# A decoder block's two attention layers: the weighted products of two steps joined, in steps 12 and 15

**Trace summary.** One profiled execution on the slowest core, in us unless ns is written; L12 is line 12 of the kernel. 1 busy time (PEld: TensorE's weight loads), 2 busy tenths in 40 slices (PEclk: granted clock), 3 DMA queues, 4 the chain that ended last, 5 costly groups with the idle time before them and its releaser, 6 DMA issues.

```text
span 240.4 us, 3593 instructions; the slowest of 8 cores (238.1 to 240.4 us)
## 1 busy us (share of the span) xinstructions
PE 229.9 (96%) x1174; PEld 144.1 (60%) x1174; DVE 188.5 (78%) x267; ACT 146.3 (61%) x271; POOL 143.9 (60%) x155
## 2 busy tenths in 40 slices
PE   7999999999999979999999999999999999999990
PEld 7678878755445435447788887644443454468850
DVE  2569999978989989976771378968989898767953
ACT  4645552177699777861963451388777676715862
POOL 2069996049298951959891066079389805908543
PEclk9999999999999999999999999999999999999996
DMA  6998799482691040589058389672000000000004
GB/s 139 321 309 289 179 208 207 95 190 53 200 282 50 0 177 0 175 192 312 26 119 190 76 186 209 162 171 76 0 7 2 0 3 3 0 1 4 0 0 175
DMA packets 12196, 28.76 MB, mean 120 GB/s; under 512 B 4370, under 2 KB 4626, under 8 KB 11282
## 3 DMA queue, kind: packets, MB, share of 16 engines
q1 hardware_dynamic: 12178, 28.54, 44.8%
HBM read 14.70 MB, written 1.05 MB: 66 GB/s over the span
## 4 chain that ended last, share of the span: by engine, by line
PE 67%; SPq 8%; DVE 7%; DMA 7%; ACT 4%; issue 3%; POOL 1%; POOLq 0%; DVEq 0%; ACTq 0%
PE g L1475 15%; PE o_acc L1389 12%; PE x L1363 10%; PE x L1441 7%; PE g L1306 7%; PE g L1343 6%; PE s_acc L1405 4%; SPq L373 4%; DMA acc<-rotary 4%; DMA q_stack<-neg_rows 3%; PE x L1590 1%; PE x L1607 1%; DVE o_lo L1051 1%; DVE o_acc L964 1%; DVE s_acc L964 1%
## 5 line engine op out<-in xcount | busy, mean ns | idle before, releaser
L989 DVE TENSOR_REDUCE neg_max<-x 128x2 f32<-128x1024 f32 x64 | 75.6, 1214 | 9.2 <-PE x L1363 9.2
L770 ACT ACTIVATE prob<-g 128x512 f32<-128x512 f32 x112 | 60.8, 595 | 22.1 <-PE g L1475 21.7
L1475 PE MATMUL g<-q_stack,k_stack 98*128 98x512 f32 x128 | 46.6, 436 | 1.8 <-DMA q_stack<-neg_rows 1.6
L1475 PEld LDWEIGHTS g<-q_stack,k_stack 98*128 98x128 f32 x128 | 21.7, 187 | 35.9 <-ACT prob L770 22.7
L1363 PE MATMUL x<-k_stack,q_stack 96*128 96x512 f32 x128 | 38.9, 404 | 0.0
L548 POOL TENSOR_TENSOR acc<-res,prob 128x512 f32<-128x512 f32 x16 | 21.4, 1370 | 22.8 <-PE s_acc L1405 12.4
L548 POOL TENSOR_TENSOR acc<-prob 128x512 f32<-128x512 f32 x16 | 21.0, 1344 | 23.3 <-PE s_acc L1405 13.3
L1389 PE MATMUL o_acc<-prob,values 128*32 128x512 f32 x224 | 29.8, 604 | 0.0
L1363 PEld LDWEIGHTS x<-k_stack,q_stack 96*128 96x128 f32 x128 | 23.0, 189 | 7.4 <-DVE neg_max L989 2.5
L1306 PE MATMUL g<-x_hi,w_hi 128*128 128x512 f32 x48 | 19.5, 406 | 0.3 <-ACT x_hi L801 0.2
L1306 PE MATMUL g<-x_lo,w_hi 128*128 128x512 f32 x48 | 18.9, 394 | 0.0
(11 more groups left out here) (189 smaller groups left out, 445.6 us busy)
## 6 DMA issues: line engine op xcount, KB each, us to landing
k_stack<-prob SPq DMA_DIRECT2D x42, 128.0 KB, 2.4
q_stack<-o_hi SPq DMA_DIRECT2D x16, 128.0 KB, 2.5
q_stack<-acc SPq DMA_DIRECT2D x14, 128.0 KB, 2.3
prob<-xT SPq DMA_DIRECT2D x4, 256.0 KB, 4.8
prob<-a_wq SPq DMA_DIRECT2D x4, 256.0 KB, 8.2
acc<-rotary SPq DMA_DIRECT2D x2, 512.0 KB, 9.3
res<-rotary SPq DMA_DIRECT2D x2, 512.0 KB, 11.3
raw<-a_wv SPq DMA_DIRECT2D x1, 1024.0 KB, 11.8
```

The lines of the kernel that those rows point to most:

```text
L770: act.activation(p_tile(layer, n)[:, c], G[i % NG][:, :], ACT.Exp, scale=SCALE).then_inc(g_evac, 1)
L989: dve.reduce_max(neg_max[:, a % 2, col:col + 2], X[n % NX][:, :].rearrange("p (t k) -> p t k", t=2), AX.X, negate=True).then_inc(x_done, 1)
L1475: pe.matmul(g_bank(("score", layer, n, c))[:, :], k_stack[0:98, slot, P * kt:P * kt + P], q_stack[0:98, slot, :], start=True, stop=True).t ...
```

**Timings so far.**

- measured time, median of 3 runs: 243.68 us (242.15 to 243.96)
- the profiled execution's own time: 242.16 us
- span of its slowest core, shown here: 240.4 us (all cores 238.1 to 240.4)
- TensorE matmul busy: 229.9 us, 96%
- VectorE busy: 188.5 us, 78%
- ScalarE busy: 146.3 us, 61%
- GpSimd busy: 143.9 us, 60%
- TensorE's share of the chain that ended last: 67%

**Computes.**

```python
x = layernorm(x + self_attn(x))                 # with biases and rotary q, k
x = layernorm(x + cross_attn(x, ctx_1024))      # no biases, q from x, k and v from ctx
x = layernorm(x + ffn(x))                       # 512 -> 64 units, each with 16 inner ones -> 512

# both attentions, for every head
scores = einsum('bhqd,bhkd->bhqk', qh, kh) / sqrt(32)
attn = softmax(scores, axis=-1)
out = einsum('bhqk,bhkd->bhqd', attn, vh)       # "weighted products"
return out.reshape(b, s, D) @ W0 (+ b0)         # "output products"
```

**Patch.** In steps 11 and 15 of each layer the place between the score tiles c = 1 and c = 2 now holds the step's output products (for step 11 those of query tile 1 with head group 0, for step 15 those of query tile 3 with head group 1). The weighted products that stood there, those of steps 10 and 14, are made later: those of step 10 directly ahead of those of step 11, within step 12; those of step 14 directly ahead of those of step 15, behind the last step's sums. No product is added or left out.

```diff
+PUT_OFF = (11, 15)
...
                         if c == 1 and n == 0:
                             max_scores(layer, s, 0)
+                        elif c == 1 and n in PUT_OFF:
+
+                            if s < H:
+                                max_scores(layer, s, 0)
+                            for t, group in FILL[n]:
+                                out_products(layer, t, (group,))
                         elif c == 1:
+                            if n - 1 in PUT_OFF:
+                                weighted(layer, n - 2)
                             weighted(layer, n - 1)
                             if n > 4 and kt == 1:
                                 sum_rest(layer, g - 1).then_inc(s_full, 1)
...
                         sum_rest(layer, NGRP - 1, start=False, stop=False)
                         pe.wait_ge(g_evac, GI["score", layer, n, NC - 1] + 1)
                         sums(p_tile(layer, n), False, True).then_inc(s_full, 1)
+                        weighted(layer, n - 1)
                         weighted(layer, n)
 
                     for j in range(2):
-                        if s < H and (n or j):
+                        if s < H and (j or n and n not in PUT_OFF):
                             max_scores(layer, s, j)
...
-                    for t, group in FILL.get(n, ()):
+                    for t, group in () if n in PUT_OFF else FILL.get(n, ()):
                         out_products(layer, t, (group,))
```

**Predicted.** TensorE was taken to bound the kernel, stopped only by the maxima step 12 needs. +1.7 us at step 12, less perhaps 0.1, and -0.7 at step 15 made about +0.9 on 243.68: predicted 244.5 us, range 242.7 to 246.0.

**Effect.** Slower: a run takes 1.3% more time than it did.

The changed kernel takes 246.20 us (245.53 to 246.99), the kernel before 243.07 us over the runs that stand beside it: ratio 1.0129, 95% interval 1.0085 to 1.0173, about 3.1 us slower. The prediction was 244.5 us, at most 246.0. Four executions more than 1.5% above the fastest of their kernel are in none of the ratios and sortings: one of the kernel before with a whole die at a clock of 0.82 (267.65 us), and three in which a single core had a low mean clock, 0.979 to 0.985 (247.45 us of the kernel before, and 246.28 and 247.09 us of the second and the fourth experiment).

A forecast was written before the change was run, and what follows sets the result against it.

The forecast's parts named there:

- Step 12 starts when it did: Step 12: it waits for the DMA of the maxima, turned in the unchanged step 10, so its start does not move.
- 0.86 us more behind the wait, in each layer: Step 12, behind the wait: it gets 0.86 us more work, +1.7 us over two layers.
- The pause costs nothing more: Step 11: it loses a block of over a microsecond ahead of a wait ending at the same time; nothing gained, no cost counted.
- 0.7 us gained at step 15: Step 15: the block of step 14 joins that of step 15, saving a passage: about -0.35 us a layer, -0.7 us in both.
- less 0.1: Second layer, step 12: perhaps 0.1 us off the +1.7 us where a core did not wait.
- The way named for a larger loss: Step 15's later weighted result delays last output products 0.5 us a layer, passages save nothing: 246.4 us; over 1% slower 0.10.

The follow-up runs named there:

- the second: Step 15 of each layer as in the change, step 11 as before, against the kernel before: 243.48 us, ratio 1.0016.
- the fourth experiment: Step 11 alone changed, but step 10's weighted products put at the end of step 11, ahead of step 12's wait, against the kernel before: 243.55 us, ratio 1.0014.

**Why the prediction was wrong.**

The measured outcome is 3.1 us slower (243.07 to 246.20 us, ratio 1.0085 to 1.0173). Its main cause is that work moved from ahead of a DMA wait to behind it, in step 12 of each layer, which is paid twice: once as the work itself, 0.86 us a layer, and once because the longer pause it left let TensorE's clock fall to half in the first layer, 1.5 to 3.0 us on the cores where that happened.

- **Step 12 starts when it did: right.** The prediction held that step 12 waits for the DMA that brings the row maxima, so that taking the weighted products out of step 11 gains nothing. From the turn of the maxima to the start of step 12 the first layer took 4.63 us before and 4.50 us after on the slowest cores (3.3 to 4.6 us over all cores, before and after), the second 3.41 and 3.42 us.
- **0.86 us more behind the wait, in each layer: right.** On cores at full clock the stretch from the start of step 12 to the weighted products of step 13 grew from 4.18 to 5.04 us, in both layers: 1.7 us. With the gap filled by throwaway products, so that no core lost its clock, the kernel took 244.11 us. The kernel before took 242.6 us in its executions without a core of low mean clock, so this measures 1.5 us for the term.
- **The pause costs nothing more: the step that failed.** The prediction said of the block that leaves step 11 that nothing is gained, and put the longer pause in its place at nothing without a reason. In the first layer the idling ahead of step 12 went from at most 1.35 us to as much as 2.46 us. Five of eight cores then ran at half clock (0.50 of 2.4 GHz, so 1.2 GHz) for some 3 us behind it, and took 6.5 to 6.7 us for the stretch that the three others did in 5.04 or 5.05. The time is that of the slowest core, so one fallen core is enough. With step 11 alone changed the kernel took 246.75 us; with five throwaway products in the pause, and nothing else changed, 244.11 us. That pair shows the cause: work was added and 2.6 us came back. The Trainium skill, TensorE: Matmul & The Clock Gate, section on HAM oscillation, tells of this mechanism: a wait for a DMA between bursts of matmuls makes the clock gate throttle, and the next burst starts cold. This case's trace agrees, with granted clocks of 0.50 behind the pause. The waits in that section's example last some 3 to 5 us; here single pauses of 1.43 to 2.46 us were enough, and the measurement decides.
- **0.7 us gained at step 15: wrong, some 0.25 us is lost.** The prediction counted 0.35 us a layer for weighted products that no longer stand between the scores. But the second pair of scores of the step waits there for ScalarE, whose exponentials must first empty the banks: in the first layer its weight loads idled 0.45 and 0.30 us for it, and the sums stood 2.25 us behind the start of the step, where it was 2.24. In the second layer they came 0.17 us earlier. Behind the sums the block moved there adds 0.86 us, and the three output products moved away from there give back only 0.70. From the start of the step to a later product, with the same work in between, that is 0.14 us more in the first layer and 0.11 us more in the second. With step 15 alone changed the ratio to the kernel before was 1.0016 (0.9988 to 1.0045), which leaves out a gain of 0.7 us.
- **The sum.** Forecast: 1.7 less 0.1 less 0.7, so +0.9 us (on 243.68 us that is 244.6; the prediction wrote 244.5). Shown: 1.7 for the work, 0.25 for step 15, and at least 1.5 us for the clock, so +3.4 us or more, beside a measured 3.1. The kernel before has cores that fall in some of its own executions, so its median already holds a part of the clock term, and the terms need not add up closer than this. The two misses, 1.5 and 0.95 us, point the same way and put the time just over the range.
- **The way named for a larger loss** (a late weighted result that delays the last output products by 0.5 us in each layer, and no saved passages: 246.4 us) came close to the measured time by chance: no wait of that size stands behind step 15 in the traces, and with step 15 alone changed the kernel took 243.48 us.

Putting the weighted products back ahead of the wait, with the rest of step 11 as changed and step 15 as before, gave 243.55 us, ratio 1.0014 (0.9979 to 1.0050): of the loss nothing that can be told from zero is left, so it hangs on which side of the wait they stand.

What stays open: why the low clock lasted about 3 us on some cores and about twice that on one with only step 11 changed (distance 8.06 us instead of 5.04), and what decides the fall near the border. A core with the weighted products ahead of the wait idled 1.46 us and kept its clock, while one of the changed kernel fell after 1.43 us.

**What to carry to other kernels.**

Where an engine waits for a DMA that it doesn't hasten itself, the work ahead of the wait is free, as long as it ends before the DMA does, and the work behind it is paid in full: move work forward across such a wait, never back. On TensorE the work ahead has a second value, since it keeps the clock up; before emptying a pause, look at how near the kernel already is to a fall, on every core and not only on the slowest one, and price the fall (here 1.5 to 3.0 us) beside the work. A block taken from between two products is a gain only if the second was not waiting for another engine, so look at when its bank comes free.

**What the runs showed of the hardware.**

- The clock fell after pauses of 1.43 to 2.46 us in the first layer. In the second layer a pause of 1.23 us left it alone.
- The kernel before was already at the edge. With step 15 alone changed, and so its step 11 left alone, one core idled 1.53 us ahead of step 12 and fell, and of its own executions 8 of 26 had a core with a mean clock of 0.99 or less: median 243.7 us against 242.6 us for the rest. Part of what looks like the scatter of a kernel can be such a fall; of the kernel before itself no execution with a fall was looked into, so this is read from mean clocks alone.
- From the turn of the maxima to the start of step 12, which waits for their DMA, it was 3.3 to 4.6 us in the first layer, by core, while the DMA engines were busy 0.55 to 0.79 of the time (84 to 88 us). In the second layer, where they were busy 0.02 at most (190 to 194 us), it was 3.3 to 3.4 us on every core. That the other transfers hold the maxima up was not tested. In the changed kernel the five cores with the late maxima (3.62 to 4.64 us) fell, and the three with 3.31 to 3.41 us did not.
- The profile's busy time of TensorE is full at half clock (2.00 of 2.00 us at a clock of 0.50). The fall is seen in the clock digits, the clock column of the windows and the length of one product.
